# Reordering the conditioning stage of a gated attention kernel, and making its rotary tables one layer ahead

### What does this kernel compute?

```python
def _L0_xattn_ref(x, w1, v1, w2):            # w1 = v1 = w2 = ctx_1024
    h1 = jnp.einsum('eth,efh->etf', x, w1)
    h2 = jnp.einsum('eth,efh->etf', x, v1)
    g = jax.nn.gelu(h1, approximate=False) * h2
    return jnp.einsum('etf,efh->eth', g, w2)

x = x + tanh(g_xattn[0]) * _L0_xattn_ref(_layernorm(x), ctx_1024, ctx_1024, ctx_1024)
x = x + tanh(g_ffn[0]) * _L0_ffn_ref(_layernorm(x), Wqkv, q_scale, k_scale, Wo, ln_g, ln_b, W1, b1, W2, b2)

# _L0_ffn_ref, for each of 6 layers, with x shifted by one token in half of its features
x = attn_layer(shift_tokens(x), Wqkv[i], q_scale[i], k_scale[i], Wo[i]) + x
x = ffn_layer(shift_tokens(x), ln_g[i], ln_b[i], W1[i], b1[i], W2[i], b2[i]) + x
# attn_layer: q and k are normalized, scaled by q_scale and k_scale, and rotated by position
```

### What was edited?

The identity is loaded second in its queue and the gates second in the other. The tables' scales (QS) get a buffer of their own. TensorE multiplies zeros five times (128x512) before the identity is waited for. VectorE does the first two products between the normalizations of the quarters, and waits for the gates' tanh after them. The fill of PW moves to the start of GpSimd's stream. TensorE's waits ahead of the layers are moved to their first users. Tables of layer l are made within the layers, in the third step of layer l - 1.

```diff
@@ -39,6 +39,7 @@
 BLOCKS = [((0, 2), (1, 3)), ((1, 3), (0, 2))]
 SQS = 4
 LO, HI = slice(0, D // 2), slice(D // 2, D)
+WARM = 5
 PARTS = [(0, 4), (4, 8), (8, 12), (12, 16)]
 
 
@@ -70,6 +71,7 @@
         TA = sb("TA", [P, DEPTH, TILES * 2 * DH])
         TB = sb("TB", [P, DEPTH, TILES * 2 * DH])
         mask = sb("mask", [P, TILES, 2 * WIN])
+        QS = sb("QS", [P, DEPTH, 2 * DH])
         cosc = sb("cosc", [P, TILES * 2 * DH])
         sinc = sb("sinc", [P, TILES * 2 * DH])
         maskb = sb("maskb", [P, TILES, 2 * WIN], BF16)
@@ -114,7 +116,6 @@
         RVa = pt[:, 192:192 + NB * TILES]
         CTX = T2[:, 0:4, :].rearrange("p a n -> p (a n)").rearrange("p (k d) -> p k d", d=D)
         Y = V[:, 2, :, :].rearrange("p t n -> p (t n)").rearrange("p (k d) -> p k d", d=D)
-        QS = QT[:, 0:3, :].rearrange("p a n -> p (a n)").rearrange("p (l n) -> p l n", l=DEPTH)
         XCT = [OTS[:, 2 * i:2 * i + 2, :].rearrange("p a n -> p (a n)") for i in range(2)]
         Us = [OTS[:, 4 + 2 * i:6 + 2 * i, :].rearrange("p a n -> p (a n)") for i in range(2)]
         Gs = [PB[:, i, 0:HPC, :].rearrange("p h n -> p (h n)") for i in range(2)]
@@ -126,6 +127,7 @@
         M0 = bank("M0", [P, CH])
         M1 = bank("M1", [P, CH])
         HB = [M1, M0, M1]
+        MX = [M0, M1]
 
         x_in = [sem(f"x_in{i}") for i in range(4)]
         ctx_in = [sem(f"ctx_in{i}") for i in range(4)]
@@ -142,6 +144,7 @@
         tanh_done = sem("tanh_done")
         tab_done = sem("tab_done")
 
+        warm_in = sem("warm_in")
         f_stats = sem("f_stats")
         f_mv = sem("f_mv")
         f_eps = sem("f_eps")
@@ -250,11 +253,10 @@
 
         @block.sync
         def _(sp):
-            for i in range(4):
+            sp.dma_start(X1[:, quarter(0), :], x_v[:, quarter(0), :]).then_inc(x_in[0], 16)
+            sp.dma_start(ident[:, :], c_ident).then_inc(ident_in, 16)
+            for i in range(1, 4):
                 sp.dma_start(X1[:, quarter(i), :], x_v[:, quarter(i), :]).then_inc(x_in[i], 16)
-            sp.dma_start(ident[:, :], c_ident).then_inc(ident_in, 16)
-            sp.dma_start(gates[:, 0:1], wide(g_xattn.rearrange("(a n) -> a n", a=1), 0, P)).then_inc(gates_in, 16)
-            sp.dma_start(gates[:, 1:2], wide(g_ffn.rearrange("(a n) -> a n", a=1), 0, P)).then_inc(gates_in, 16)
             sp.dma_start(QS[:, :, 0:DH], wide(q_scale.rearrange("(a l) d -> a l d", a=1), 0, P)).then_inc(scale_in, 16)
             sp.dma_start(QS[:, :, DH:2 * DH], wide(k_scale.rearrange("(a l) d -> a l d", a=1), 0, P)
                          ).then_inc(scale_in, 16)
@@ -369,8 +371,12 @@
                 pe.wait_ge(y_ready, b + 1)
                 after(pe, yf_in, b - 1)
                 for t in range(TILES):
-                    last = tr((M0, M1)[b % 2][:, t * P:(t + 1) * P], Y[:, b * TILES + t, :], ident[:, :])
+                    last = tr(MX[b % 2][:, t * P:(t + 1) * P], Y[:, b * TILES + t, :], ident[:, :])
                 last.then_inc(xt_mm, 1)
+
+            pe.wait_ge(warm_in, 1)
+            for _ in range(WARM):
+                mm(KB[0][:, :], T1[:, 0, 0:P], T1[:, 0, :], start=True, stop=True)
 
             pe.wait_ge(ident_in, 16)
             for b in range(NB + 3):
@@ -378,11 +384,6 @@
                 hidden(b - 1)
                 mixed(b - 3)
                 turn_y(b - 5)
-
-            pe.wait_ge(const_in, 16 * 3)
-            pe.wait_ge(f_x1, NB)
-
-            pe.wait_ge(bf_done, 2)
 
             def step(n):
                 turn(n - 2, 7)
@@ -439,6 +440,8 @@
                     else:
                         pe.wait_ge(y_ready, n + 1)
                     pe.wait_ge(wqkv_in, 16 * 3 * (layer(n) + 1))
+                if n == 0 and i < 2:
+                    pe.wait_ge(f_x1, NB - 1 + i)
                 bank_read(pe, n, i - 2)
                 mm(KB[i % 2][:, :], YF[:, n % NB, t * P:(t + 1) * P], Wqkv[:, layer(n) % 2, c * CH:(c + 1) * CH],
                    start=True, stop=True).then_inc(chunk_mm, 1)
@@ -481,6 +484,7 @@
                 if part == 0:
                     pe.wait_ge(tq_evac, 8 * m + 4 * t + 3)
                     if m == 0 and t == 0:
+                        pe.wait_ge(bf_done, 2)
                         for a in range(2):
                             mm(SP[:, a, :, :], identb[:, :], wide(maskb[:, t:t + 1, :], 1, BLK), start=True,
                                stop=False, skip_group_check=True)
@@ -617,7 +621,10 @@
         @block.scalar
         def _(act):
             f = act.activation
-            for i in range(4):
+            act.dma_start(CTX[:, quarter(0), :], ctx_v[:, quarter(0), :]).then_inc(ctx_in[0], 16)
+            act.dma_start(gates[:, 0:1], wide(g_xattn.rearrange("(a n) -> a n", a=1), 0, P)).then_inc(gates_in, 16)
+            act.dma_start(gates[:, 1:2], wide(g_ffn.rearrange("(a n) -> a n", a=1), 0, P)).then_inc(gates_in, 16)
+            for i in range(1, 4):
                 act.dma_start(CTX[:, quarter(i), :], ctx_v[:, quarter(i), :]).then_inc(ctx_in[i], 16)
             for third in range(3):
                 cols = slice(third * INNER, (third + 1) * INNER)
@@ -643,8 +650,8 @@
                 if not 0 <= b < NB:
                     return
                 act.wait_ge(xt_mm, b + 1)
-                f(YF[LO, b, 0:SEQ], (M0, M1)[b % 2][LO, 0:SEQ], ACT.Copy)
-                f(YF[HI, b, 1:SEQ + 1], (M0, M1)[b % 2][HI, 0:SEQ], ACT.Copy).then_inc(yf_in, 1)
+                f(YF[LO, b, 0:SEQ], MX[b % 2][LO, 0:SEQ], ACT.Copy)
+                f(YF[HI, b, 1:SEQ + 1], MX[b % 2][HI, 0:SEQ], ACT.Copy).then_inc(yf_in, 1)
 
             for b in range(NB + 3):
                 evac_in(b)
@@ -779,6 +786,7 @@
             tt, ts, stt = dve.tensor_tensor, dve.tensor_scalar, dve.scalar_tensor_tensor
             dve.memset(YF[D // 2:D, :, 0:1], 0.0).then_inc(zeroed, 1)
             dve.memset(XS[D // 2:D, :, 0:1], 0.0).then_inc(zeroed, 1)
+            dve.memset(T1[:, 0, :], 0.0).then_inc(warm_in, 1)
             dve.memset(U[P // 2:P, 2, :], 1.0).then_inc(zeroed, 1)
             dve.memset(KT[:, :, 0:WIN], 0.0).then_inc(zeroed, 1)
 
@@ -810,12 +818,6 @@
                 normalize(2 * i, f_xn)
                 normalize(2 * i + 1, f_xn)
 
-            quarter_stats(0)
-            for i in range(4):
-                if i < 3:
-                    quarter_stats(i + 1)
-                quarter_in(i)
-
             def product(b):
                 if not 0 <= b < NB:
                     return
@@ -840,8 +842,18 @@
                 dve.wait_ge(f_rv, 4 + b + 1)
                 normalize(b, y_ready)
 
+            quarter_stats(0)
+            quarter_stats(1)
+            quarter_in(0)
+            quarter_stats(2)
+            quarter_in(1)
+            quarter_stats(3)
+            product(0)
+            quarter_in(2)
+            product(1)
+            quarter_in(3)
             dve.wait_ge(tanh_done, 1)
-            for b in range(NB + 3):
+            for b in range(2, NB + 3):
                 product(b)
                 residual(b - 2)
                 normed(b - 3)
@@ -999,7 +1011,8 @@
         def _(pool):
             tt, ts = pool.tensor_tensor, pool.tensor_scalar
             pool.memset(negh[:, :], -0.5).then_inc(zeroed, 1)
-            pool.wait_ge(zeroed, 5)
+            pool.memset(PW[:, :, :, :, :], 0.0).then_inc(zeroed, 1)
+            pool.wait_ge(zeroed, 6)
 
             def power(rv, mv, eps_done, k, done):
 
@@ -1027,14 +1040,11 @@
 
             for i in range(4):
                 inverse_in(i)
-            pool.memset(PW[:, :, :, :, :], 0.0).then_inc(zeroed, 1)
             pool.wait_ge(scale_in, 16 * 2)
             pool.wait_ge(const_in, 16 * 3)
             tables(0)
             for b in range(NB):
                 inverse_x1(b)
-            for l in range(1, DEPTH):
-                tables(l)
 
             def step(n):
                 scale(n - 1, 3)
@@ -1057,6 +1067,8 @@
                 scale(n, 0)
                 scale(n, 1)
                 scale(n, 2)
+                if n % NB == 2 and n // NB + 1 < DEPTH:
+                    tables(n // NB + 1)
 
             def inverse_deviation(q):
                 if not live(q):
```

### Where does the old version spend its time?

One profiled execution on the slowest core, in us unless ns is written; L12 is line 12 of the kernel. 1 busy time (PEld: TensorE's weight loads), 2 busy tenths in 40 slices (PEclk: granted clock), 3 DMA queues, 4 the chain that ended last, 5 costly groups with the idle time before them and its releaser, 6 DMA issues.

```text
span 1490.8 us, 54535 instructions
## 1 busy us (share of the span) xinstructions
PE 1436.3 (96%) x23106; PEld 973.6 (65%) x23106; DVE 1358.4 (91%) x2280; ACT 1099.9 (74%) x1762; POOL 1154.6 (77%) x1158
## 2 busy tenths in 40 slices
PE   6779999999999999999999999999999999999986
PEld 5346666666666666666666666666666666666665
DVE  7689999999999999999999999999999999999963
ACT  4467777777777777777777777777777877777762
POOL 3867887788788778878878887887888788778850
PEclk9889999999999999999999999999999999999998
DMA  7011211121122112112211311211131121112112
GB/s 219 1 28 29 47 38 29 28 55 43 43 62 65 29 29 66 47 43 60 52 29 28 84 43 43 62 37 29 42 84 43 43 50 34 29 29 55 29 32 52
DMA packets 50602, 70.39 MB, mean 47 GB/s; under 512 B 9396, under 2 KB 24248, under 8 KB 50360
## 3 DMA queue, kind: packets, MB, share of 16 engines
q1 hardware_dynamic: 47816, 64.28, 18.7%
q10 hardware_dynamic: 2544, 2.62, 0.6%
HBM read 18.64 MB, written 1.05 MB: 13 GB/s over the span
## 4 chain that ended last, share of the span: by engine, by line
PE 91%; DVE 3%; POOL 2%; ACT 2%; issue 1%; DMA 1%; SPq 0%; POOLq 0%; DVEq 0%; ACTq 0%
PE KB L443 34%; PE TQ L474 12%; PE M L544 10%; PE TQ L528 10%; PE SP L496 10%; PE M L581 9%; PE M L594 4%; POOL T L1100 1%; PE M L565 1%; PE M L557 1%; DMA gates<-in_g_ffn 1%; ACT SQ L771 0%; PE SP L350 0%; DVE T L910 0%; DVE T L913 0%
## 5 line engine op out<-in xcount | busy, mean ns | idle before, releaser
L443 PE MATMUL KB<-Wqkv,YF 128*128 128x512 f32 x1152 | 594.0, 612 | 13.6 <-DVE T L913 12.1
L1089 POOL TENSOR_TENSOR T<-T 128x512 f32<-128x512 f32 x384 | 482.8, 1274 | 143.2 <-DVE T L913 143.0
L1100 POOL TENSOR_TENSOR T<-T,RN 128x512 f32<-128x512 f32 x384 | 390.6, 1044 | 18.4 <-ACT RN L702 18.3
L910 DVE TENSOR_TENSOR T<-KB,TA 128x512 f32<-128x512 f32 x384 | 261.1, 680 | 17.8 <-ACT SQ L771 13.6
L771 ACT ACTIVATE SQ<-KB 128x512 f32<-128x512 f32 x384 | 228.8, 596 | 52.2 <-PE KB L443 43.8
L913 DVE TENSOR_TENSOR T<-KB,TB 128x512 f32<-128x512 f32 x384 | 261.0, 680 | 0.0
L1075 POOL TENSOR_TENSOR PB<-PB,RS 128x1024 f32<-128x1024 f32 x96 | 182.7, 1903 | 88.4 <-DVE RS L966 88.4
L443 PEld LDWEIGHTS KB<-Wqkv,YF 128*128 128x128 f32 x1152 | 189.2, 191 | 91.2 <-issue 55.5
L924 DVE TENSOR_REDUCE SSQ<-SQ 128x8 f32<-128x512 f32 x384 | 244.1, 667 | 0.7 <-ACT SQ L771 0.7
L474 PEld LDWEIGHTS TQ<-ident,T 128*128 128x128 f32 x1536 | 179.4, 142 | 99.9 <-issue 76.3
L474 PE MATMUL TQ<-ident,T 128*128 128x128 f32 x1536 | 224.7, 279 | 5.3 <-POOL T L1100 3.8
(11 more groups left out here) (76 smaller groups left out, 1656.1 us busy)
## 6 DMA issues: line engine op xcount, KB each, us to landing
PW<-PT SPq DMA_DIRECT2D x336, 128.0 KB
Wqkv<-in_L_ffn_Wqkv SPq DMA_DIRECT2D x15, 512.0 KB, 4.4
Wo<-in_L_ffn_Wo SPq DMA_DIRECT2D x6, 512.0 KB, 5.1
PW<-PT SPq DMA_DIRECT2D x48, 64.0 KB
W<-in_L_ffn_W SPq DMA_DIRECT2D x6, 341.0 KB
Wqkv<-in_L_ffn_Wqkv ACTq DMA_DIRECT2D x3, 512.0 KB, 9.5
T<-in_ctx ACTq DMA_DIRECT2D x4, 256.0 KB, 6.9
X<-in_x SPq DMA_DIRECT2D x4, 256.0 KB, 6.2
```

Source lines behind the costliest of these rows:

```text
L443: mm(KB[i % 2][:, :], YF[:, n % NB, t * P:(t + 1) * P], Wqkv[:, layer(n) % 2, c * CH:(c + 1) * CH], start=True, stop=True).then_inc(chunk_ ...
L910: tt(T1[:, (8 * n + i) % T1S, :].rearrange("p (k d) -> p k d", k=HPC), raw.rearrange("p (k d) -> p k d", k=HPC), wide(TA[:, layer(n):layer ...
L1089: tt(v, v, T2[:, (8 * n + i) % T2S, :], ALU.add).then_inc(added, 1)
L1100: tt(v, v, wide(r.rearrange("p (h a) -> p h a", a=1), 2, DH), ALU.mult).then_inc(qk_ready, 1)
```

### How fast was the old version?

| | |
|---|---|
| median of three runs | 1487.21 us |
| profiled execution, its own time | 1492.59 us |
| its span in the profile | 1490.8 us |
| busy: TensorE, VectorE, GpSimd, ScalarE | 1436.3, 1358.4, 1154.6, 1099.9 us |
| chain of waits: TensorE, VectorE, GpSimd, ScalarE, issue, DMA | 91%, 3%, 2%, 2%, 1%, 1% |
| mean granted TensorE clock | 0.989 |

### What was predicted before the run?

Past the conditioning stage it took TensorE as the bound (91% of the chain of waits). From 1487.2 us, minus 6.3 at the start, plus 4.5 for the tables, it reached 1485.4 us, range 1479.5 to 1490.5.

### Faster or slower?

The kernel needs nearly the same time, 0.33% more.

The kernel became slower. Over 20 executions each the median is 1495.72 us after the change (1489.91 to 1500.31) and 1490.76 us before it (1486.92 to 1495.67); the ratio is 1.0033 with a 95% interval of 1.0021 to 1.0044, so about 5 us slower (3.1 to 6.6 us). The profiled executions lie above these medians: that of after, 1500.31 us, by 4.6 us, and that of before, 1492.59 us, by 1.8 us.

The account below looks back on a forecast made before the run.

Parts of the forecast that it names:

- 6.3 us won at the start: Conditioning stage before the layers: ends some 5.8 us earlier, plus perhaps 0.5 from dropping the wait for all residuals.
- 4.5 us lost by the tables: Layer steps: GpSimd's table operations between the third and fourth scaling delay TensorE by 0.9 us, five times.
- 0.3 us of slack: Layer step: seventh scaling ends at 420.56 us, its consumer, the second half of a transpose pair, starts near 420.9.
- up to 1.5 us exposed in each set: Layer steps with tables: of a set's 1.8 us on GpSimd, up to 1.5 us reaches TensorE.
- shorter waits later in the step give some back: Rest of a step with tables: shorter waits reduce each set's cost from up to 1.5 us to 0.9 us.
- The slower way: Whole kernel: all 1.8 us of each set exposed, 9 us, and only 3 us of start gain: 1493 us; slower: 0.06.
- from there VectorE repeats the same work: Conditioning stage, third product to first rotary product: VectorE's work is unchanged, so the stage ends some 5.8 us earlier.
- The zeros: Start, TensorE: multiplications out of the way by about 10 us at worst; slower case has half pace into the first transposes.

### Why was the prediction wrong?

The prediction was 1485.4 us from a base of 1487.2, a gain of 1.8 us: 6.3 us won at the start, 4.5 us lost by the tables. Measured was a loss of about 5 us (3.1 to 6.6). The main cause of the slower time is where the tables of layers 1 to 5 now stand: ahead of scalings that TensorE waits for. Each set lengthens its step by 1.55 to 1.67 us, 8.1 us in five steps. Moving the tables and nothing else made the kernel before slower by a ratio of 1.0077 (1.0052 to 1.0102), and with the whole change but the same tables placed before the sixth addition, in GpSimd's idle time, the lengthening was gone (0.5 us left in sum) and the ratio was 0.9984 (0.9965 to 1.0002). The start won 5.1 us in the trace, so the two terms as measured make a loss of 3.0 us; for the other 2 us no cause is shown.

- **The cost of the tables: mechanism right, size wrong.** The prediction named the place, the 0.3 us of slack before the seventh transpose, and up to 1.5 us exposed in each set. It then took off a part, because "shorter waits later in the step give some back, so I take 0.9 us, five times: 4.5 us". That is the step that failed: nothing was given back, and it was 1.6 us, five times. The 0.3 us of slack wasn't there either: it was read in one step, and in the five steps that now carry tables the transposes of before began 0.06, 0.09, 0.21, 0.17 and 0.09 us after the seventh scaling had ended, where 0.06 us is what they take when TensorE waits for it. So nearly all of the 1.66 us by which a set delays the scalings was exposed. The trace of before could have told both. TensorE's waits between 140 and 1400 us came to 1.6 us in all, 0.04 us a step, so there was nothing later in the step to shrink. GpSimd does catch up in each step (it waits 2.2 us before the sixth addition in a middle step of before), but TensorE's later work stays moved by the whole of it.
- **The slower way was seen and thought unlikely.** The prediction's own slower case had the sets exposed wholly, 9 us in five layers. It asked in addition that the start gain only 3 us, and so reached 1493 us; slower was given a chance of 0.06. The first half came true without the second: 8.1 us lost, against 5.1 us won. The base, too, was 1490.8 us in the longer measurement, 3.5 us above the three runs that the prediction started from.
- **The start: nearly right in the trace.** Expected were the first product near 13 us and the third near 17; they came at 13.13 and 16.37. Expected was the first rotary product 5.8 us sooner; it came 4.8 us sooner, since "from there VectorE repeats the same work" left out GpSimd and the clock. The first sequence's inverse root, which began at 24.83 us before, now fell due while layer 0's tables, begun at 18.92 us when the mask had landed, stood ahead of it. VectorE waited 1.51 us for it. TensorE, idle for 1.97 us, then ran at half clock, and VectorE waited 2.18 us for it, against 0.51 us at the same product of the kernel without zeros. Up to ScalarE's first square of the layers' first projection, the start was 5.1 us shorter where 6.3 us were expected.
- **The zeros.** The prediction gave the multiplications by zeros only a part in keeping the first transposes at full pace. They did that: 0.11 us from one transpose to the next after them, 0.21 us in the kernel before. Without them the first product came 0.74 us later (13.67 us, against 12.93 us in the kernel that differs only by having them), yet the start's lead was no smaller: that first square came at 35.42 us, against 37.14 us. The Trainium skill's page "TensorE: Matmul & The Clock Gate", Part 1, says that "the default state is throttled, and activity releases the throttle"; the paces after the zeros and without them agree. And the pace wasn't kept: in the changed kernel TensorE stood idle for 1.97 us before 22.30 us, and from 22.4 to 25.8 us the granted clock was 0.51, the 1.2 GHz level; without the zeros the idle time there was 1.15 us and the clock stayed at 1.00. These are single traces.
- **What stays open.** With the tables put back where they were and the rest of the change kept, the gain was only 0.7 us (3.4 faster to 2.1 slower) although its trace leads by 6.7 us at that first square. The short waits of TensorE for which the profile shows no releaser ("issue") were 1.6 and 2.3 us in the two kernels with the old start and 3.4 to 4.6 us in the four with the new one; from before to after the change they grew by 2.5 us. The traces show where they stand: all 43 of them between 140 and 1400 us, in six traces, fall on the same place, within one instruction, when TensorE's instructions are counted in blocks of 256, and TensorE goes on 1.2 to 1.6 us after a 16 KiB transfer on the instruction queue has ended. A trace has 184 of these transfers, as many as there are such blocks, and most blocks bring no wait. So the waits are most likely for blocks of instructions that landed late. Why these came late, and whether the new start brings more of them or one trace each shows chance, is not known. Nor was it measured what each part of the new start brings.

### What carries over to other kernels?

Work moved onto an engine with idle time is priced at the place where it is put in that engine's order: by the slack of the next results that the bottleneck waits for, read in the very steps that will carry the work, and not by the engine's busy share. GpSimd was busy 77% of the span, and yet the same 1.66 us cost 1.6 us of a step behind the third scaling and nothing before the sixth addition, where GpSimd waited for VectorE anyway. Take something off such a cost only if the trace shows waits of the bottleneck that can shrink; with a TensorE that waits 0.04 us a step, all that is exposed is paid.

### What was unexpected of the hardware?

GpSimd's fill of PW stood beside a slow VectorE in the kernel before:

```profile
13.87 2.66 POOL L1030 MEMSET PW<- 128x3072 f32 x1
...
13.95 3.23 DVE L797 TENSOR_SCALAR V<-X,PT 128x128 f32<-128x128 f32 x4 [0.47 <-POOL PT L1008]
```

The four normalizations of 128x128 took 3.23 us beside the fill, and again 3.23 us in the kernel with only the tables moved; they took 1.11 us in the changed kernel, where the fill runs from 0.77 us. The Trainium skill's "GPSIMD Engine Reference", Key points, says that GpSimd shares its SBUF interfaces with VectorE, with contention for VectorE's instructions "in a 2-port perf mode or with two SBUF inputs". The durations agree with a shared interface; the mode is not in the trace. How much of the start's gain comes from these 2 us isn't shown, since in the kernel before VectorE still waited 0.75 us for ScalarE behind them.

Raising the clock early didn't keep it up here. In the kernel with the zeros and the tables in GpSimd's idle time 0.51 was granted from 22.4 to 25.8 us, as in the changed kernel, after TensorE had waited 2.0 us for VectorE. In these traces the half pace of that stretch cost more than the zeros had won: the kernel without them was 0.74 us later at the first product and 1.72 us sooner at the layers' first square.
